# The triangular inversion of the first stage on diagonal blocks of 64, with its first waits split

**Profiler page.** How to read it: one execution, slowest core, us unless ns; L and a number is a source line. 1 busy time by engine, 2 the same in 40 slices (tenths; PEclk the granted TensorE clock), 3 DMA queues, 4 the chain that set the end, 5 groups by cost and what they waited for, 6 DMA issues and landing times.

```text
span 1672.3 us, 67208 instructions
## 1 busy us (share of the span) xinstructions
PE 1591.6 (95%) x29072; PEld 938.3 (56%) x29072; DVE 1253.5 (75%) x1683; ACT 1080.7 (65%) x1843; POOL 1386.3 (83%) x1726
## 2 busy tenths in 40 slices
PE   5986899999999999999999999999999999999994
PEld 4963455655555555565555555555555555555552
DVE  5447777777787787787787787777777787778863
ACT  3234766767766776766766767676766766766661
POOL 6318898988988988988998988988998998988971
PEclk9987999999999999999999999999999999999998
DMA  5000000010000010000010000010000000000000
GB/s 191 2 26 1 28 9 8 3 59 9 3 22 9 3 59 9 3 21 9 3 59 9 3 22 9 3 59 9 3 22 9 2 10 9 4 21 9 7 11 26
DMA packets 24534, 32.70 MB, mean 20 GB/s; under 512 B 2372, under 2 KB 21424, under 8 KB 23344
## 3 DMA queue, kind: packets, MB, share of 16 engines
q1 hardware_dynamic: 24240, 28.41, 5.2%
HBM read 21.06 MB, written 1.05 MB: 13 GB/s over the span
## 4 chain that ended last, share of the span: by engine, by line
PE 82%; POOL 8%; issue 5%; DVE 3%; ACT 1%; DMA 0%; SPq 0%; POOLq 0%; DVEq 0%; ACTq 0%
PE psq L245 19%; PE ring L265 18%; PE ring L253 9%; PE ring L300 9%; PE ring L310 8%; PE pss L284 7%; PE ring L317 3%; PE pss L276 1%; PE ring L326 1%; PE ring L355 1%; POOL qa L1290 1%; POOL qa L1245 1%; POOL qa L1236 1%; POOL qa L1294 1%; POOL pr L1240 1%
## 5 line engine op out<-in xcount | busy, mean ns | idle before, releaser
L245 PE MATMUL psq<-wqk,x0S 128*128 128x512 f32 x768 | 383.0, 622 | 5.5 <-ACT x0S L990 3.7
L265 PE MATMUL ring<-mh,x0S 128*32 128x512 f32 x3072 | 367.2, 595 | 0.4 <-ACT uT L1158 0.4
L1245 POOL TENSOR_TENSOR qa<-qa,qb 128x1024 f32<-128x1024 f32 x96 | 228.3, 2378 | 65.6 <-DVE qb L857 65.5
L1236 POOL TENSOR_TENSOR qa<-qa,qb 128x1024 f32<-128x1024 f32 x96 | 226.9, 2364 | 6.8 <-DVE qb L785 6.8
L245 PEld LDWEIGHTS psq<-wqk,x0S 128*128 128x128 f32 x768 | 136.1, 192 | 133.0 <-issue 117.2
L253 PEld LDWEIGHTS ring<-ident,qa 64*128 64x128 f32 x3072 | 110.5, 139 | 158.8 <-issue 104.7
L866 DVE TENSOR_REDUCE ss<-sq 128x16 f32<-128x1024 f32 x96 | 117.1, 1220 | 104.0 <-ACT sq L1062 104.0
L300 PE MATMUL ring<-u,pT 128*32 128x128 f32 x6144 | 187.6, 274 | 3.8 <-ACT pT L1129 3.5
L1290 POOL TENSOR_TENSOR qa<-qa,rn 128x1024 f32<-128x1024 f32 x96 | 182.7, 1903 | 7.5
L1240 POOL TENSOR_TENSOR pr<-pr,rden 128x1024 f32<-128x1024 f32 x96 | 184.0, 1916 | 2.0 <-DVE rden L814 2.0
L1294 POOL TENSOR_TENSOR qa<-qa,rn 128x1024 f32<-128x1024 f32 x96 | 183.2, 1908 | 0.0
(11 more groups left out here) (161 smaller groups left out, 3005.1 us busy)
## 6 DMA issues: line engine op xcount, KB each, us to landing
wqk<-in_wqk SPq DMA_DIRECT2D x6, 1024.0 KB, 4.8
mvT<-in_mvT SPq DMA_DIRECT2D x6, 512.0 KB, 3.6
wo<-in_wo SPq DMA_DIRECT2D x6, 512.0 KB, 5.0
xf<-x SPq DMA_DIRECT2D x24, 128.0 KB
xf<-x SPq DMA_DIRECT2D x24, 127.0 KB
rope<-in_rope SPq DMA_DIRECT2D x1, 2048.0 KB, 10.2
w<-in_w SPq DMA_DIRECT2D x6, 341.0 KB, 7.1
xmid<-in_x SPq DMA_DIRECT2D x4, 256.0 KB, 5.4
```

Source lines behind the costliest of these rows:

```text
L245: return mm(psq[:, 512 * (n % 2):512 * (n % 2) + 512], x0S[:, tile * P:tile * P + P], wqk[:, l % 2, 512 * n:512 * n + 512], start=True, st ...
L265: last = mm(bank[WIN * g:WIN * g + WIN, :], x0S[:, tile * P + WIN * w:tile * P + WIN * w + WIN], mh[:, l % 2, g, :, :].rearrange("p j n -> ...
L1236: g_.tensor_tensor(qa[:, t % 2, 1024:2048], qa[:, t % 2, 1024:2048], qb[:, 1024:2048], ALU.add).then_inc(sum_k, 1)
L1245: g_.tensor_tensor(qa[:, t % 2, 0:1024], qa[:, t % 2, 0:1024], qb[:, 0:1024], ALU.add).then_inc(sum_q, 1)
```

**Timings so far.**

| | before |
|---|---|
| median of 3 runs | 1675.6 us (1674.8 to 1677.26) |
| the profiled execution, its time and its span | 1674.12 us, 1672.3 us |
| mean granted TensorE clock, share of full | 0.985 |
| TensorE busy, share of the span | 95% |
| GpSimd, VectorE, ScalarE busy | 83%, 75%, 65% |
| VectorE's subtraction of a round, 128x1024 | 1.22 us |
| ScalarE's eviction of a product, 128x512 | 0.585 us |
| GpSimd's masking of a level, 128x512 | 1.393 us |

**Reference program.**

```python
x = x + layernorm(attn(layernorm(x)))      # part one, below
x = x + layernorm(ffn(layernorm(x)))       # part two: six layers

def attn(x, W0, Wkv, bkv, eta):            # b = 1, d = 128, 2048 tokens
    v = einsum('bsd,ed->bse', x, Wkv[d:]) + bkv[d:]
    scale = 2.0 / (b * d)
    def step(W, inp):
        xt, vt = inp
        y = xt @ W.T
        err = y - vt
        return W - eta * scale * (err.T @ xt), y
    _, ys = scan(step, W0, (x over tokens, v over tokens))
    return ys
```

**Change tried.** The six levels up to blocks of 64 are worked on the two diagonal 64x64 blocks alone. They are kept side by side: rows 0 to 63 hold the upper block, rows 64 to 127 the lower one, so that each chunk has 64 columns instead of 128. Each 128x128 matmul becomes two of 64x64 on the two diagonal quarters of the array. `gram` writes the diagonal blocks and the two others in two separate fields. The last round makes the lower left block only: one product of 64x64 on each side for each chunk, and a scaled eviction with -1. The full inverse is held in `c_inv`, which GpSimd sets to zero during round 1. The level table shrinks from 128x8x128 to 128x8x64.

The first waits are split: TensorE starts on the identity matrix alone, VectorE waits for eta and the level table after the statistics of group 1 instead of for all six constants after those of group 0, and the rest of the constants is waited for where it is used. The level table is loaded behind x(2) instead of before it. Elsewhere the statistics of the final norm get a buffer for each group, the three Gelus are written out one by one with one more wait in the latter two, and a load of weights is written at step 6 of a layer instead of step 7.

```diff
+BLK = P // 2
...
-LOAD_W = 7
+LOAD_W = 6
...
-        fmv = sb("fmv", [P, QUAD, 2])
-        fvare = sb("fvare", [P, QUAD])
-        frstd = sb("frstd", [P, QUAD])
+        fmv = sb("fmv", [P, GROUPS, QUAD, 2])
+        fvare = sb("fvare", [P, GROUPS, QUAD])
+        frstd = sb("frstd", [P, GROUPS, QUAD])
...
-        c_g = quads(sq[:, :, :].rearrange("p a n -> p (a n)"))
-        c_mm = qa[:, :, :].rearrange("p a n -> p (a n)").rearrange("p (g t k n) -> p g t k n", g=GROUPS, t=2, k=QUAD)
-        c_q = quads(qb[:, :])
-        c_b = [quads(u4[:, i, :, :].rearrange("p w n -> p (w n)")) for i in range(2)]
+        c_g = sq[:, :, :].rearrange("p a n -> p (a n)").rearrange("p (g o k n) -> p g o k n", g=GROUPS, o=2, k=QUAD)
+
+
+        c_mm = qa[:, 0, :].rearrange("p (g t k n) -> p g t k n", g=GROUPS, t=2, k=QUAD)
+        c_inv = quads(qa[:, 1, :])
+        c_q = qb[:, 0:1024].rearrange("p (g k n) -> p g k n", g=GROUPS, k=QUAD)
+        c_b = [u4[:, i, 0:2, :].rearrange("p w n -> p (w n)").rearrange("p (g k n) -> p g k n", g=GROUPS, k=QUAD)
+               for i in range(2)]
...
-        level = mh_flat[:, 0:(LEVELS + 1) * P].rearrange("p (v n) -> p v n", n=P)
+        level = mh_flat[:, 0:(LEVELS + 1) * BLK].rearrange("p (v n) -> p v n", n=BLK)
...
-        pair = [psq, pss]
-        quarter = [t[:, 512 * i:512 * i + 512].rearrange("p (k n) -> p k n", k=QUAD) for t in (psq, pss) for i in range(2)]
+        blocks = [t[:, 512 * i:512 * i + 512].rearrange("p (o k n) -> p o k n", o=2, k=QUAD) for t in (psq, pss) for i in range(2)]
+        rblock = [t[:, 0:256].rearrange("p (k n) -> p k n", k=QUAD) for t in ring]
+        BOTH = [slice(0, BLK), slice(BLK, P)]
+        LO, HI = BOTH
...
-        NCONST, NTABLES = 6, 6
+        NCONST, NTABLES = 3, 6
...
                 pe.wait_ge(a_xT, g + 1)
                 for k in range(QUAD):
-                    last = mm(quarter[g][:, k, :], c_xT[:, g, k, :], c_xT[:, g, k, :], start=True, stop=True)
+                    for o in range(2):
+                        for p in range(2):
+                            last = mm(blocks[g][BOTH[p], o, k, :], c_xT[:, g, k, BOTH[p]], c_xT[:, g, k, BOTH[p ^ o]],
+                                      start=True, stop=True)
                 last.then_inc(a_gram, 1)
 
             def below(r, g):
 
-                pe.wait_ge(a_b, 4 * r + g + 1)
+                if r < ROUNDS - 1:
+                    pe.wait_ge(a_b, 4 * r + g + 1)
                 if r == 0:
                     pe.wait_ge(a_m0, 2 * g + 1)
                 else:
                 if r == 1:
                     pe.wait_ge(a_v, g + 1)
                 for k in range(QUAD):
-                    last = mm(rbank[g][:, k, :], c_b[r % 2][:, g, k, :], c_mm[:, g, 1, k, :], start=True, stop=True)
+                    if r < ROUNDS - 1:
+                        for rows in BOTH:
+                            last = mm(rblock[g][rows, k, :], c_b[r % 2][rows, g, k, :], c_mm[rows, g, 1, k, :], start=True, stop=True)
+                    else:
+                        last = mm(rblock[g][LO, k, :], c_g[HI, g, 1, k, :], c_inv[HI, g, k, HI], start=True, stop=True)
                 last.then_inc(a_Q, 1)
 
             def update(r, g):
 
                 pe.wait_ge(a_q, 4 * r + g + 1)
-                n = 4 * r + g
-                if n < 2:
-                    pe.wait_ge(a_m0, 4 * n + 4)
-                else:
-                    pe.wait_ge(a_m, n - 1)
-                bank = pair[g % 2]
                 if r == 0:
                     pe.wait_ge(a_m0, 2 * g + 2)
                 for k in range(QUAD):
                     if r < ROUNDS - 1:
-                        mm(bank[:, k * P:k * P + P], c_q[:, g, k, :], c_mm[:, g, 0, k, :], start=True, stop=True)
-                    last = mm(bank[:, 512 + k * P:512 + k * P + P], c_mm[:, g, 0, k, :], c_q[:, g, k, :],
-                              start=True, stop=True)
+                        for rows in BOTH:
+                            mm(blocks[g][rows, 0, k, :], c_q[rows, g, k, :], c_mm[rows, g, 0, k, :], start=True, stop=True)
+                        for rows in BOTH:
+                            last = mm(blocks[g][rows, 1, k, :], c_mm[rows, g, 0, k, :], c_q[rows, g, k, :], start=True, stop=True)
+                    else:
+                        last = mm(blocks[g][LO, 1, k, :], c_mm[LO, g, 0, k, :], c_q[LO, g, k, :], start=True, stop=True)
                 last.then_inc(a_U, 1)
 
             def targets(g):
 
+                wait(pe, s_const, 16 * NCONST)
                 for k in range(QUAD):
                     last = mm(rbank[g][:, k, :], c_xT[:, g, k, :], wvT, start=True, stop=True)
                 last.then_inc(a_V, 1)
                 pe.wait_ge(a_m, 4 * ROUNDS - 4 + g + 1)
                 wait(pe, freed[bank], n)
                 for k in range(QUAD):
-                    last = mm(rbank[bank][:, k, :], c_xn[:, g, k, :], c_mm[:, g, 1, k, :], start=True, stop=True)
+                    last = mm(rbank[bank][:, k, :], c_xn[:, g, k, :], c_inv[:, g, k, :], start=True, stop=True)
                 last.then_inc(filled[bank], 1)
 
             def apply_v(g):
                 bank, n = take("qp", g)
                 wait(pe, freed[bank], n)
                 for k in range(QUAD):
-                    last = mm(rbank[bank][:, k, :], c_mm[:, g, 1, k, :], x0T[:, QUAD * g + k, :], start=True, stop=True)
+                    last = mm(rbank[bank][:, k, :], c_inv[:, g, k, :], x0T[:, QUAD * g + k, :], start=True, stop=True)
                 last.then_inc(filled[bank], 1)
...
+            pe.wait_ge(s_ident, 16)
             turn_in(0)
             turn_in(1)
             gram(0)
...
-                if g == 0:
-                    dve.wait_ge(s_const, 16 * NCONST)
+                if g == 1:
+                    dve.wait_ge(s_level, 32)
                     v.tensor_scalar(coef[:, 0:1], eta_bc[:, :], 2.0 / P, None, ALU.mult).then_inc(s_cv, 1)
                     dve.wait_ge(s_cv, 2)
                     v.tensor_scalar(coef[:, 1:2], coef[:, 0:1], -1.0, None, ALU.mult).then_inc(s_cv, 1)
...
             for g in range(GROUPS):
                 dve.wait_ge(a_g, g + 1)
                 for t in (1, 0):
-                    v.scalar_tensor_tensor(c_mm[:, g, t], quarter[g], coef[:, 1:2],
-                                           level[:, (0, LEVELS)[t], :].unsqueeze(1).broadcast_to([P, QUAD, P]),
+                    v.scalar_tensor_tensor(c_mm[:, g, t], blocks[g][:, 0], coef[:, 1:2],
+                                           level[:, (0, LEVELS - 1)[t], :].unsqueeze(1).broadcast_to([P, QUAD, BLK]),
                                            ALU.mult, ALU.mult).then_inc(a_low, 1)
                 for t in (1, 0):
                     dve.wait_ge(a_low, 2 * g + 2 - t)
-                    v.tensor_tensor(c_mm[:, g, t], c_mm[:, g, t], ident[:, :].unsqueeze(1).broadcast_to([P, QUAD, P]),
+                    v.tensor_tensor(c_mm[:, g, t], c_mm[:, g, t], level[:, LEVELS, :].unsqueeze(1).broadcast_to([P, QUAD, BLK]),
                                     ALU.add).then_inc(a_m0, 1)
+            wait(dve, s_const, 16 * NCONST)
             for r in range(ROUNDS):
                 for g in range(GROUPS):
                     dve.wait_ge(a_U, 4 * r + g + 1)
-                    lo = 512 * (r == ROUNDS - 1)
-                    both = c_mm[:, g].rearrange("p t k n -> p (t k n)")[:, lo:]
-                    v.tensor_tensor(both, both, pair[g % 2][:, lo:], ALU.subtract).then_inc(a_m, 1)
+                    if r < ROUNDS - 2:
+                        v.tensor_tensor(c_mm[:, g], c_mm[:, g], blocks[g], ALU.subtract).then_inc(a_m, 1)
+                    elif r == ROUNDS - 2:
+                        wait(dve, s_iz, 1)
+                        v.tensor_tensor(c_mm[:, g, 0], c_mm[:, g, 0], blocks[g][:, 0], ALU.subtract)
+                        for rows in BOTH:
+                            last = v.tensor_tensor(c_inv[rows, g, :, rows], c_mm[rows, g, 1], blocks[g][rows, 1], ALU.subtract)
+                        last.then_inc(a_m, 1)
+                    else:
+                        v.tensor_scalar(c_inv[LO, g, :, HI], blocks[g][LO, 1], -1.0, None, ALU.mult).then_inc(a_m, 1)
                     if r == 0:
...
-            for r in range(ROUNDS):
+            for r in range(ROUNDS - 1):
                 for g in range(GROUPS):
                     pool.wait_ge(a_g, g + 1)
+                    if r == 1 and g == 0:
+                        pool.wait_ge(a_m0, 2 * GROUPS)
+                        g_.memset(qa[:, 1, :], 0.0).then_inc(s_iz, 1)
                     if r >= 2:
                         pool.wait_ge(a_Q, 4 * r - 8 + g + 1)
-                    g_.tensor_tensor(c_b[r % 2][:, g], c_g[:, g], level[:, r + 1, :].unsqueeze(1).broadcast_to([P, QUAD, P]),
+                    g_.tensor_tensor(c_b[r % 2][:, g], c_g[:, g, 0], level[:, r + 1, :].unsqueeze(1).broadcast_to([P, QUAD, BLK]),
                                      ALU.mult).then_inc(a_b, 1)
...
```

(65 more changed lines are left out.)

**Effect.** Faster: a run takes 2.6% less time than it did.

The changed kernel took 1632.7 us (median of 4 runs, 1631.06 to 1633.79) against 1676.43 us (4 runs, 1674.8 to 1678.93): a ratio of 0.9737, 95% interval 0.972 to 0.9754, or 43.7 us less. The profiled execution shows a span of 1630.2 us against 1672.3, 42.1 us less.

A forecast was written before the change was run, and what follows sets the result against it. In the first stage one wait, for the constant bv, and then TensorE were taken to bound the kernel. Savings of 16 us (front), 20 (rounds) and 3 (last round) make 39: 1675.6 - 39 = 1637 us, range 1630 to 1647.

The forecast's parts named there:

- the sum: First stage: 16 us saved up to the end of round 0, 20 in four rounds, 3 in the last; 39 in all.
- The rounds: Inversion on TensorE: 96 overlapping 64x64 products replace 48 matmuls of 128 columns, 5.8 us a round instead of 10.72; 20 us saved.
- The last two rounds: End of the inversion: round 4 at 5.8 us like the others; the last works on one half only, 3 us more saved.
- The front: Start to round 0's end: only identity and level table waited for, masked matrices built faster, end near 30 us; 16 us saved.
- The main loop's order is untouched, so the whole 39 us should reach the end.: Main loop: moved load and final-norm buffers change nothing there, so the full 39 us saving reaches the end, giving 1637 us.
- The way to slower: First stage: small matmuls don't overlap, cost more per issue, clock falls to 1.2 GHz; about 1680 us; slower given 0.01.

**Why the prediction was right on the time, and where its steps were off.**

**The main cause is the first stage: 36.7 of the 42.1 us of the profiled execution.** Of these 15.4 us were gained by the end of round 0 and 21.9 us in rounds 1 to 5 of the inversion, where two 64x64 products on different quarters of the array run at once. The prediction said 1637 us, 39 us saved in the first stage and nothing elsewhere; measured were 1632.7 us and 43.7 saved. The time was inside its range, but the gain is made up of two parts of which it knew one: the first stage gave 2.3 us less than forecast, and the main loop gave 7.4 us that were not in the sum. That the two together fell inside the range is in part luck.

- **The rounds.** It said that two 64x64 products on different rows and columns overlap, so that a round of 96 takes 5.8 us instead of 10.72 for 48 products of 128 columns. A round takes 5.65 us, 59 ns a product. With the products ordered so that neighbours lie on the same quarter of the array, the same 96 took 8.33 us, and the first projection of the main loop started 12.7 us later. The Trainium skill, TensorEngine Tiling (Array Packing), Key Properties, has it that different tiles can load weights and multiply in parallel; the trace agrees (59 against 87 ns).
- **The last two rounds.** 16.1 us (78.01 to 94.09) became 9.35 (47.44 to 56.79). Rounds 1 to 5 together gave 21.9 us where 23 were forecast. The last round gave 3.7 instead of 3. What is missing lies in round 4, for which the sum had 5.8 us like the others: VectorE makes three subtractions for each group there, of 0.42 us each, and TensorE waits for them until 55.15, where 5.65 us a round would have ended it at 53.1. Another 0.6 us were given back between the first product with the inverse and the first projection, 20.1 us instead of 19.5.
- **The front.** 16 us were forecast up to the end of round 0, 15.4 measured (45.85 to 30.45). One statement in it was wrong, and the description of the change had it too: TensorE does not start on the identity matrix alone. The wait for the last three constants is still at the head of its program, and its first product starts at 10.34 us, when bv has landed. With that wait taken out TensorE started at 8.92, and the time stayed (1632.12 us; the first projection 0.6 us earlier). The wait that counted was VectorE's: with the first waits and the order of the first transfers put back as they were, the first masked matrix started at 20.4 instead of 15.05 us and the first projection at 83.1 instead of 76.9 (1636.06 us). The wait and the order of transfers were put back together, and no run tells them apart. Building the masked matrices took 7.3 us (15.05 to 22.4) instead of the 9 to 10 forecast, but round 0 is then held by TensorE itself, which has the four unhalved `targets` to do (1.09 us each), so that end came at 30.45 as forecast (30).
- **"The main loop's order is untouched, so the whole 39 us should reach the end."** This step failed, by 7.4 us in the loop's favour and 2.0 us back behind it. TensorE's instruction queue brings its instructions in packets of 256. In the kernel before, the scores, 256 instructions in 1.27 us, began 7 to 14 instructions behind the start of a packet on every twelfth tile and used it up while the latest packet had started only 0.3 to 0.5 us ahead of the burst. TensorE stood at the packet's end with nothing in the profile to wait for: the burst took 0.7 to 1.1 us longer, six times, 4.8 us in all. The changed kernel has 1,128 instructions of TensorE more ahead of the loop, 4.4 packets, and its bursts didn't meet a late packet: the seven that begin as close behind a packet's start had the latest one started 1.9 to 2.2 us ahead, and none stopped. That the count of instructions does it is shown by runs: with 128 more instructions at its head the changed kernel took 1640.56 us, 8 us more, with such stops again (three in the scores, four in transposes); the kernel before with 256 more kept its six stops at the same tiles; with 128 more it lost them in the scores and got seven others behind them, six in transposes and one in a projection (1677.08 us, no gain). The changed kernel and the three runs of it that add nothing at its head ran the stretch from the 21st tile to the last in 1162.9 to 1163.3 us, the kernel before and the three with added products in 1168.7 to 1171.9. The Trainium skill, Runtime: NRT & Kernel Launch, Instruction fetch mechanics, tells of blocks of 16 KiB or 256 instructions and calls the cost of crossing one mostly hidden; the packets here have that size (3.77 MB in 230), and the trace shows it as not hidden where the stream runs densest, 0.7 to 1.1 us a stop.
- **The end.** Behind the last projection the same 716 matmul records took 70.3 us instead of 68.3, at a granted clock of 0.85 instead of 0.89 of full. This is the one profiled execution and not the change: in the three other runs of the changed kernel that add nothing at its head (products in another order, first waits as before, TensorE on the identity alone) the same stretch took 68.5 to 68.8 us.
- **The way to slower** (no overlap, dearer issue, a lower clock over the whole stage) didn't come. In the rounds the granted clock was 1.00 of full (2.4 GHz) in both kernels, but for 3.4 us at its lower level (1.2 GHz) at 35.4 us before; after, such a stretch of 3.4 us came at 56.2 us, as the last round ended.

What stays open: 2.6 of the 7.4 us of the loop (7.4 less the six steps) weren't told apart. They lie in smaller steps, 0.9 us in the first layer, 1.1 in the last and 0.6 between; in the first layer the clock differed as well (0.72 of full granted from 113.6 to 156 us before, 0.76 from 76.9 to 119 after), so that part need not come from the change. That the packets are what TensorE waits for is inferred: 34 gaps in eight traces all lie where one packet ends, give or take the records that a trace lacks, each ends 2.2 to 2.8 us after the start of the latest packet, and they move with the count of instructions. Why a packet starts late at one place and in time at another can't be seen in the profile.

**What to carry to other kernels.**

Small products that lie on disjoint rows and columns of the array should be issued in alternation: here the order alone is a third of a round. A wait named first in the chain isn't worth its length unless what follows it binds the path: in the kernel before, the transfer of bv led to VectorE, and splitting that wait was worth 6.2 us in the trace; in the changed kernel the same transfer led to TensorE, and taking that wait out gave 0.6. In a long unrolled kernel the count of instructions ahead of a dense loop can move its time: 128 more cost the changed kernel 8 us (0.5%) and the kernel before about 1. A gain or loss of that size needs a control with a shifted stream before it is put down to the change.

**What the runs showed of the hardware that was not expected.**

- TensorE's instruction packets of 256 instructions show in the time: bursts of 256 instructions that take 1.27 us took 0.7 to 1.1 us longer (one 2.1) where they began just behind the start of a packet and the latest packet had started only 0.3 to 0.5 us ahead of them (for the one of 2.1, 1.0 us into the burst). Where it had started 1.9 us ahead or more, bursts at the same place took 1.27 us. In the kernel before the stops lie at a fixed distance of 7,168 instructions = 28 packets, moved by 128 instructions more and unmoved by 256.
- A 64x64 f32 product costs 59 ns when its neighbour lies on the other diagonal quarter and 87 ns in runs of four or eight on the same one, switches included (0.12 us within a run); a 128x128 one costs 223 ns. The two diagonal quarters write to the same PSUM bank, on different partitions, and overlap all the same.
